# Output phases with X in other buffers and ternary weights prepared in the projection; late block work of the last scan on another timetable

**Trace summary.** How to read it: one execution, slowest core, us unless ns; L and a number is a source line. 1 busy time by engine, 2 the same in 40 slices (tenths; PEclk the granted TensorE clock), 3 DMA queues, 4 the chain that set the end, 5 groups by cost and what they waited for, 6 DMA issues and landing times.

```text
span 3381.4 us, 32670 instructions
## 1 busy us (share of the span) xinstructions
PE 3001.3 (89%) x9564; PEld 1764.1 (52%) x9564; DVE 2485.6 (74%) x2615; ACT 1624.2 (48%) x2939; POOL 1918.8 (57%) x978
## 2 busy tenths in 40 slices
PE   2699999899799999988999999889999888888788
PEld 1344444587455555864555557645555433333376
DVE  2546544344799997459999965599999499999835
ACT  1331422244577775235666642367777354544322
POOL 6133230000699995008999940199999289898700
PEclk9899999999899999998999999989999999899898
DMA  8423411397022223531222234212222334344252
GB/s 223 75 63 69 89 42 44 134 330 270 22 102 104 104 104 112 201 143 49 100 104 104 104 125 173 103 60 102 104 105 104 110 111 143 110 151 152 76 180 91
DMA packets 139946, 396.31 MB, mean 117 GB/s; under 512 B 15750, under 2 KB 31680, under 8 KB 127424
## 3 DMA queue, kind: packets, MB, share of 16 engines
q1 hardware_dynamic: 130624, 361.45, 30.4%
q0 software_dynamic: 9216, 33.56, 5.0%
HBM read 306.87 MB, written 88.08 MB: 117 GB/s over the span
## 4 chain that ended last, share of the span: by engine, by line
PE 23%; DVE 17%; POOL 9%; issue 8%; ACT 2%; DMA 1%; POOLq 0%; DVEq 0%; SPq 0%; ACTq 0%
DVE l_ps L1994 12%; PE l_ps L1486 12%; POOL l_dBu L1261 6%; DVE l_g L2008 4%; PE l_ps L1456 3%; PE l_ps L1410 3%; PE l_ps L1304 3%; PE l_ps L1367 1%; PE l_ps L1318 1%; POOL l_g L1245 1%; DMA l_w_out_rows<-in_w_out 1%; ACT l_ps L1740 1%; POOL l_s L1253 1%; POOL l_s L1279 0%; ACT L1747 0%
## 5 line engine op out<-in xcount | busy, mean ns | idle before, releaser
L1994 DVE TENSOR_TENSOR_SCAN l_ps<-l_ps,l_dBu 128x512 f32<-128x512 f32 x1024 | 1197.2, 1214 | 20.2 <-ACT l_ps L1740 12.3
L1261 POOL TENSOR_TENSOR l_dBu<-l_s,l_rep 128x2048 f32<-128x2048 f32 x256 | 1168.3, 4564 | 12.8 <-DVE l_ps L1994 12.3
L1456 PE MATMUL l_ps<-l_g,l_ident 128*128 128x512 f32 x1536 | 779.8, 633 | 179.3 <-DVE l_g L2008 178.4
L1740 ACT ACTIVATE l_ps<-l_s,l_cols 128x512 f32<-128x512 f32 x1024 | 684.7, 684 | 395.4 <-DVE l_g L2008 365.0
L2008 DVE TENSOR_TENSOR l_g<-l_ps,l_rep 128x1024 f32<-128x1024 f32 x512 | 626.6, 1224 | 36.6 <-DVE l_ps L1994 0.5
L1318 PE MATMUL l_ps<-l_Th,l_w_in_parts 128*128 128x512 f32 x1536 | 591.9, 442 | 0.1
L1456 PEld LDWEIGHTS l_ps<-l_g,l_ident 128*128 128x128 f32 x1536 | 296.5, 199 | 517.9 <-issue 282.9
L1253 POOL TENSOR_TENSOR l_s<-l_s,shared 128x512 f32<-128x512 f32 x64 | 81.6, 1275 | 647.2 <-DVE l_rep L1969 414.2
L1318 PEld LDWEIGHTS l_ps<-l_Th,l_w_in_parts 128*128 128x128 f32 x1536 | 288.6, 188 | 133.5 <-issue 78.7
L1245 POOL TENSOR_TENSOR l_g<-l_g 128x512 f32<-128x512 f32 x256 | 326.4, 1275 | 36.0 <-DVE l_g L2008 26.8
L1318 PE MATMUL l_ps<-l_Tl,l_w_in_parts 128*128 128x512 f32 x768 | 300.3, 391 | 0.0
(11 more groups left out here) (245 smaller groups left out, 4155.3 us busy)
## 6 DMA issues: line engine op xcount, KB each, us to landing
l_w_in_parts<-w_in_split SPq DMA_DIRECT2D x96, 1024.0 KB, 5.0
l_ring<-in_w_out SPq DMA_DIRECT2D x128, 256.0 KB, 3.1
l_w_out_rows<-in_w_out SPq DMA_DIRECT2D x48, 512.0 KB, 3.7
l_ring<-in_w_in SPq DMA_DIRECT2D x32, 512.0 KB, 5.4
w_in_split<-l_wh SPq DMA_DIRECT2D x32, 512.0 KB, 5.7
w_in_split<-l_wl SPq DMA_DIRECT2D x32, 512.0 KB, 6.8
gates<-l_sg_new SPq DMA_DIRECT2D x64, 256.0 KB, 2.0
l_sg_old<-gates SPq DMA_DIRECT2D x64, 256.0 KB, 2.7
```

Source lines behind the costliest of these rows:

```text
L1261: nc.gpsimd.tensor_tensor(dBu[:, q % 2, :, :], du[:, par, :].unsqueeze(1).to_broadcast([P, 4, BANK]), rep[:, 4 * q:4 * q + 4, :], ALU.mult)\
L1456: ins = nc.tensor.matmul(ps[:, YB, :], ident[:], g[:, p % 4, n, :], start=(at_ == 0 and n == 0), stop=False)
L1740: nc.scalar.activation(ps[:, HB + n % 4, :], delta[:, par, :], ACT.Exp, scale=column(j, A_0 + n))\
L1994: nc.vector.tensor_tensor_scan(ps[:, HB + n % 4, :], ps[:, HB + n % 4, :], dBu[:, (n // 4) % 2, n % 4, :], 0.0, ALU.mult, ALU.add)\
```

**Timings so far.**

| what | before |
|---|---|
| median of 3 runs | 3388.54 us (3383.86 to 3389.24) |
| profiled execution's own time | 3383.23 us |
| span in the profile | 3381.4 us, mean granted clock 0.957 |
| TensorE busy | 3001.3 us, 89% of the span |
| VectorE busy | 2485.6 us, 74% |
| GpSimd busy | 1918.8 us, 57% |
| ScalarE busy | 1624.2 us, 48% |
| output phase of unit 0, from its first product to the end of its feed-forward | 1348.63 to 1513.07 |
| the same of unit 1 | 2025.30 to 2176.35 |
| the same of unit 3 | 3223.36 to 3377.06 |
| scan of unit 3, first to last pair | about 2716 to 3203 |

**Computes.**

```python
# L1 mixer, for each batch row: D = 2048 channels, N = 16 states, L = 512 tokens
u, gate = split(hidden @ W_in.T)
u = silu(causal_conv4(u) + conv_b)
dt, Bm, Cm = split(u @ Wx.T);  each rms-normalised
delta = softplus(dt @ Wdt.T + dt_bias)
state = exp(delta * A) * state + (delta * u) * B        # scan over the tokens
y = (sum_n state * C + u * D_param) * silu(gate)
h = h + y @ W_out.T
# L1 feed-forward
w = ternary * scales            # groups of 128
h = h + layernorm(h) @ w.T
```

**Change tried.**

1. Output phases: the normalised blocks go to `Xn`, four buffers of which two are in `ring` and two in buffers of the next unit's input (before: four in `ring`). So the first two ternary weights can be written to `ring` while the projection runs (in its steps 11 and 12), and their loads are issued at step 8. Their high and low parts are also made earlier.
2. In the last output phase residual sum, statistics and normalisation go block by block instead of in three rounds over the four blocks.
3. The first two rows of y and W_out of the last phase are loaded to buffers of their own (`y2`, `w2`) at tile 14 of unit 3's scan.
4. The late block work has a new timetable: output steps at slots 1 to 5 and 8 to 13 (before 2 to 7 and 9 to 13), feed-forward at slots 25 to 29 (before 26 to 31), and the copies, statistics and turn one or two slots earlier.
5. In unit 3 `take_y` follows decay 7 instead of 4, softplus follows decays 3 to 6 instead of 5 to 8, the gating on GpSimd comes at quarter 3 instead of 2, and y is stored one tile later.

`MOVED` is 0, so all counts written with it have the values of before.

```diff
-OUT_AT = {2: (0,), 3: (1, 2), 4: (3,), 5: (4, 5), 6: (6,), 7: (7, 8), 9: (9, 10), 10: (11,), 11: (12, 13),
-          12: (14,), 13: (15,)}
-FFN_AT = {26: (16,), 27: (17, 18), 28: (19,), 29: (20, 21), 30: (22,), 31: (23,)}
-TURN_AT = 23
+MOVED = 0
+LATE_FROM = (0, 32, 64, 96)
+O_STEPS = (0, 2, 1, 2, 1, 2, 0, 0, 1, 2, 1, 2, 1, 1)
+TAKE_AT, STATS_AT, STD_AT, NORM_AT, TURN_AT, TURNED_AT = 17, 18, 21, 21, 22, 24
+FFN_FROM, F_STEPS, DONE_AT = 25, (1, 2, 1, 2, 2), 33
...
+        y2 = at("y_first_rows", 16 * KB, [P, 2, BANK], base=xT_at)
+        w2 = at("w_first_rows", 20 * KB, [P, 2, HID], base=xT_at)
+        Xn = [ring[:, 2, :], ring[:, 3, :], Hu[0], Hu[1]]
...
+        def y_row(K, j):
+            return y2[:, j, :] if K == LAST and j < 2 else yr[:, j % 2, :]
+
+        def w_row(K, j):
+            return w2[:, j, :] if K == LAST and j < 2 else wr[:, j % 4, :]
...
+                        if at_ == 0 and j == DT - 2:
+                            for n in range(2):
+                                sp.wait_ge(s_ys[n], 16 * (LAST * (DT // 2) + 1))
+                                sp.dma_start(y2[:, n, :], y_dram[LAST * DT + n, :, :]).then_inc(s_fin[n], 16)
+                                sp.dma_start(w2[:, n, :], a["w_out"][n, :, :]).then_inc(s_fin[n], 16)
+                        if at_ == 1 and j >= 2:
+                            keep_y(j - 2)
+                            gate_load(LAST, j, j % 2)
...
+                    if j == 8:
+                        tern_loads(0)
+                        tern_loads(1)
...
-                        if q == 2 and early >= 1:
+                        if q == (3 if K == LAST else 2) and early >= 1:
                             gated(j - 1, 1 - par, half - (1 - par))
...
-                        if n == 4 and early >= 1:
+                        if n == (7 if K == LAST else 4) and early >= 1:
                             take_y(j - 1)
-                        if 5 <= n < 9 and not last:
-                            softplus(K, j + 1, 1 - par, n - 5)
+                        s0 = 3 if K == LAST else 5
+                        if s0 <= n < s0 + 4 and not last:
+                            softplus(K, j + 1, 1 - par, n - s0)
...
+                    if j in (11, 12):
+                        ternary(j - 11)
...
+                if more:
+                    for n in range(len(order)):
+                        residual(n)
+                    for n in range(len(order)):
+                        residual_norm(n)
+                    for n in range(len(order)):
+                        if n >= 2:
+                            dve.wait_ge(s_xt, x0 + 2 * (n - 2) + 2)
+                        normalised(n)
                     for t in range(2):
                         low_tile(t, x0 + 2 * t, N_PAIR[t], Tl, Th, s_Tl)
+                    low_ffn(0)
...
+                    for n in range(len(order)):
+                        low_x(n, x0 + 8)
+                    low_ffn(1)
+                else:
+                    residual(0)
+                    residual_norm(0)
+                    for n in range(1, 4):
+                        residual(n)
+                        residual_norm(n)
+                        normalised(n - 1)
+                    low_x(0, x0)
+                    normalised(3)
+                    low_x(1, x0)
+                    low_ffn(0)
+                    low_x(2, x0)
+                    low_x(3, x0)
+                    low_ffn(1)
```

More of the change, by code:

```diff
@@ L761, with late_plan, put, blocks @@
 STEPS = DT + KT
-OUT_AT = {2: (0,), 3: (1, 2), 4: (3,), 5: (4, 5), 6: (6,), 7: (7, 8), 9: (9, 10), 10: (11,), 11: (12, 13),
-          12: (14,), 13: (15,)}
-FFN_AT = {26: (16,), 27: (17, 18), 28: (19,), 29: (20, 21), 30: (22,), 31: (23,)}
-TURN_AT = 23
+MOVED = 0
[3 more added lines that the diff above has]
+FFN_FROM, F_STEPS, DONE_AT = 25, (1, 2, 1, 2, 2), 33
+LATE_BLOCKS = [(LATE - 1, t) for t in range(4 - MOVED, 4)] + [(LATE, t) for t in range(4)]
+LATES = len(LATE_BLOCKS)
+def late_plan():
+    steps, at = {}, {}
+    def put(slot, name, b):
+        at.setdefault(slot, []).append((name, b))
+    for b, s0 in enumerate(LATE_FROM):
+        n = b * STEPS
+        for s, count in [(s0 + k, c) for k, c in enumerate(O_STEPS)] + \
+                        [(s0 + FFN_FROM + k, c) for k, c in enumerate(F_STEPS)]:
+            steps[s] = steps.get(s, ()) + tuple(range(n, n + count))
+            n += count
+        assert n == (b + 1) * STEPS
+        put(s0 + len(O_STEPS) - 1, "summed", b)
+        put(s0 + TAKE_AT, "take", b)
+        put(s0 + STATS_AT, "stats", b)
+        put(s0 + STD_AT, "std", b)
+        put(s0 + NORM_AT, "norm", b)
+        put(s0 + TURN_AT, "turn", b)
+        put(s0 + TURNED_AT, "turned", b)
+        put(s0 + FFN_FROM + len(F_STEPS) - 1, "ffn", b)
+        put(s0 + DONE_AT, "done", b)
+    return steps, at
+LATE_STEPS, LATE_EVENTS = late_plan()
+def blocks(K):
+    return range(4 - MOVED) if K == LATE - 1 else range(4)
 HALVES = 8
@@ L984, in norms_late, with tiles_before, po_before, pf_before @@
         def norms_late(K):
[L986 to L991, removed]
+            return LATES if K == LAST else 0
+        def tiles_before(I):
+            return 4 * I - (MOVED if I >= LATE else 0)
+        def po_before(I):
+            return I * (DT - 1) + tiles_before(I)
+        def pf_before(I):
+            return I * (KT - 1) + tiles_before(I)
+        def late_events(slot, *names):
+            return [(name, b) for name, b in LATE_EVENTS.get(slot, ()) if name in names]
         def tiles(engine, body, first, last):
@@ L1108, in late_h, with keep_y @@
                         sp.wait_ge(s_lts, tb * 16)
-                    sp.dma_start(Htb, rows(h_dram, LATE, tb)).then_inc(s_lth, 16)
+                    sp.dma_start(Htb, rows(h_dram, *LATE_BLOCKS[tb])).then_inc(s_lth, 16)
                 def late_out(tb):
                     sp.wait_ge(s_lt4, tb + 1)
-                    sp.dma_start(rows(out, LATE, tb), Htb).then_inc(s_lts, 16)
+                    sp.dma_start(rows(out, *LATE_BLOCKS[tb]), Htb).then_inc(s_lts, 16)
+                def keep_y(j):
+                    sp.wait_ge(s_y, LAST * DT + j + 1)
+                    sp.dma_start(y_dram[LAST * DT + j, :, :], u[:, j, :]).then_inc(s_ys[j % 2], 16)
                 def last_transfers(j):
-                    m, tb, part = LAST * DT + j, j // 4, j % 4
-                    steps = late_steps(j)
+                    m = LAST * DT + j
                     if j < DT - 2:
@@ L1122, in last_transfers @@
                         sp.dma_start(w_dt[:], a["w_dt"][j + 2, :, :]).then_inc(s_wdt, 16)
[L1123 to L1138, removed]
+                    for at_ in range(8):
+                        slot = j * 8 + at_
+                        for _, b in late_events(slot, "done"):
+                            late_out(b)
+                            if b + 1 < LATES:
+                                late_h(b + 1)
+                        for n in LATE_STEPS.get(slot, ()):
+                            late_w(2 * n + HALVES)
+                            late_w(2 * n + HALVES + 1)
+                        for _, b in late_events(slot, "turn"):
+                            if b + 1 < LATES:
+                                late_y(b + 1)
+                        if at_ == 0 and j == DT - 2:
[6 more added lines that the diff above has]
+                            gate_load(LAST, j, j % 2)
                 if K == LAST:
@@ L1420, in late_work @@
                 def late_work(j, at_):
[L1422 to L1434, removed]
+                    slot = j * 8 + at_
+                    for n in LATE_STEPS.get(slot, ()):
+                        late_step(n)
+                    for name, b in late_events(slot, "summed", "turn", "ffn"):
+                        if name == "summed":
+                            pe.wait_ge(s_lth, 16 * (b + 1))
+                            late_residual(s_lto)
+                        elif name == "turn":
+                            pe.wait_ge(s_ltx, b + 1)
+                            for k in range(KT):
+                                ins = nc.tensor.transpose(sums[:, P * k:P * k + P], Xtb[:, P * k:P * k + P], ident[:])
+                            ins.then_inc(s_ltt, 1)
+                        else:
+                            late_residual(s_ltf)
                 def y_sums(j, par, half, early, last, K=K, more=more):
@@ L1476, in _, with split_products @@
                 I = phase(K)
-                def split_products(parts, w, first, last, done, order, free=None):
-                    for t in order if last else range(4):
+                def split_products(parts, w, first, last, done, order, free=None, K=K):
+                    for t in [t for t in (order if last else range(4)) if t in blocks(K)]:
                         if free:
@@ L1510, in _, with summed @@
                 x0 = norms_before(K)
+                order = [t for t in H_ORDER if t in blocks(K)]
```

(144 more changed lines are left out.)

104 lines of the change are left out of this document (33 added, 71 removed).

**Predicted.** Time was set by unit 3's scan (VectorE nearly packed, TensorE also on unit 2's late products), the hand-over and the turns; 3.5 + 6.4 + 2 + 6 + 5 = 23 us off 3388.5 gave 3366 us, between 3354 and 3381.

**After the run.** Change in run time: +0.66%.

The changed kernel takes 3409.53 us (3406.54 to 3412.85, 4 runs) beside 3388.07 us before: ratio 1.0066, 95% interval 1.0048 to 1.0083. It is slower by 21.5 us; forecast were 22 us less.

A forecast was written before the change was run, and what follows sets the result against it.

The forecast's parts named there:

- The hand-over's first rows: Hand-over from unit 3's last tile to the output projection: ScalarE's 6.43 us wait for first rows goes, 6.4 us gained.
- Earlier late steps in the last tile: Last tile of unit 3's scan: late steps start and end one or two slots earlier, 3.5 us gained.
- The turns from projection to feed-forward: Output phases: ternary products and first weights' low part leave the turn; 2 us in unit 3, 6 us in units 0 and 1.
- The scan of unit 3: Unit 3's scan: spread late steps give time back; later copy and earlier softplus wait also counted; 5 us gained.
- The rival named in the prediction: Unit 3: softplus at third decay holds ScalarE behind backlogged TensorE, 3 us in 16 tiles, about 3418 us; slower 0.05.

**Why the prediction was wrong.**

The prediction summed five gains to 23 us and gave 3366 us; the kernel took 3409.5 us, slower than the 3388.1 us of before. The main cause is ScalarE's order in unit 3: softplus, which waits for TensorE's delta product, now stands behind decay 3, and the y copy, which TensorE waits for, behind decay 7. With these two and the gating put back and all else kept, the kernel took 3344.7 us, 64.9 us less, and unit 3's scan went from 527.7 to 469.0 us.

1. **The hand-over's first rows, 6.4 us: right.** The two pairs of rows loaded ahead let TensorE start 4.0 us after the y copy instead of 10.5 us: 6.5 us.
2. **Earlier late steps in the last tile, 3.5 us: did not come.** From the last VectorE product to the y copy it was 11.35 us before and 11.1 after. With copy, softplus and gating put back it is 9.6 us (3179.11 to 3188.69), so about half of the term is there without the moves. That the moves cost it because TensorE entered its last tile late is likely, but not shown.
3. **The turns from projection to feed-forward, 2 us in unit 3 and 3 us each in units 0 and 1: right.** 1.7 us was measured from the first projection product on, and 29.0 to 25.6, twice, is 3.4 us each.
4. **The scan of unit 3, counted as 5 us gained: the step that failed.** It lost 41.5 us. The prediction saw that the later copy starts TensorE's sums later and that softplus waits earlier, put no price on either, and set both off against the new timetable as if each were a delay. It looked at VectorE's waits for late decays (12.3 us before, 17.2 after); the loss came through VectorE's waits for TensorE's sums, 0.5 us before and 44.3 after. The two moves close one ring: last sum of a tile, delta product, softplus, decays 4 to 7, y copy, first sum of the next tile. Before, the copy stood next to the wait, so TensorE got its bank back about as soon as its last sum was done (0.8 us of waits in all); now four parts of softplus and four decays lie between, and TensorE stood idle for the copy 3.7 to 6.5 us in each of 15 tiles, 82.5 us in all. That costs most where TensorE has no time to give, in the tiles with unit 2's late steps. In one such tile the delta products came 33.5 us apart, and 27.9 us without a break of TensorE's once copy, softplus and gating were put back, the same matmuls between them. In tiles without late steps they came 30.7 us apart and, put back, 29.4 to 30.6: there the ring cost next to nothing.
5. **The rival named in the prediction was a part of the cause, with a chance of 0.05.** It had softplus, moved to decay 3, hold ScalarE behind a late TensorE, at 3 us in each of 16 tiles, 48 us net of all else in the scan, and 3418 us for the kernel. The scan lost 41.5 us net, so number and sign came out close, but not by that mechanism alone: with the early softplus as the only one of the three moves the kernel took 3365.4 us, 20.7 us over the 3344.7 without any, and with the late copy and gating but not softplus 3377.2, 32.5 us over. That 48 was so close is in part luck. The row that should have raised the chance is that of ScalarE's 42.3 us of waits for TensorE before the copy, with 5.5 us as the longest: it shows TensorE's last sum often ending after decay 4, so a softplus wait moved ahead of decay 4 meets the same lateness plus the delta product.
6. **The timetable was underrated.** Alone it is worth 23.0 us: 3344.7 us with it and 3367.7 without, positions as before in both. ScalarE's wait before the y copy fell from 43.9 to 6.5 us, so TensorE now mostly finishes a tile's sums before ScalarE asks; that this comes from the empty slots 6 and 7 is read from the plan, as no run changed them alone. And the block's normalisation on VectorE takes 1.09 us instead of 2.38, four times. The loss from the two moves hid this gain: 41.5 us net in the scan is about 59 lost (527.7 against 469.0) and 17 to 18 gained.

How the loss divides between the two moves depends on the order of taking them back: from the changed kernel, softplus alone gives 32.3 us, the copy with the gating 44.2, all three 64.9. The gating by itself costs little: with it kept late and the other two put back the ratio to before was 0.9897 (0.9881 to 0.9914), against 0.9874 (0.9858 to 0.9891), a difference of 6 to 8 us that is not clear of noise. The move of the store of y to one tile later stayed in all these runs; it wasn't tried apart.

With all three positions and the timetable as before, what is left of the change (first rows, later store of y, X buffers, ternary weights in the projection, block-by-block order) measured 3367.7 us, 20.5 us under before, where the prediction's terms for it sum to 14.4 us. The profiled executions of the two lie 14.5 us apart, so the other 6 us need no cause beyond the spread between executions of one kernel.

**What to carry to other kernels.**

When an instruction that waits for engine A and one that releases engine A stand in the same in-order stream, what lies between them can become idle time of A in every round: here it did, and it cost most in the rounds in which A had no time to spare. Put the release as early as its data allow and the wait as late as its consumer allows. Moving a copy later because its engine is often found waiting there can only help if nothing that waits for the same engine is left in front of it, and if the other engine doesn't need the copy to go on; here the late copy, with the gating, cost 32.5 us with softplus left where it was. Look at the engine that pays, too: only ScalarE's and GpSimd's order was changed, and the time was lost in VectorE's waits for TensorE. Work slipped between the steps of a tight loop may be best kept out of the last slots of a round, where the ring closes; the timetable that did so gained 23.0 us, but it changed other things too.

**What the runs showed of the hardware.**

The same VectorE instruction (a tensor_scalar of 128x1024 fp32 in SBUF) took 2.69 us in one slot and 1.09 us in the slot before it. Timeline of the kernel before, then of the new timetable with the positions put back:

```profile
2918.65 4.52 POOL L1261 TENSOR_TENSOR l_dBu<-l_s,l_rep 128x2048 f32<-128x2048 f32 x1
...
2921.02 2.69 DVE L1985 TENSOR_SCALAR l_xT<-l_xT,l_mv,l_rstd 128x1024 f32<-128x1024 f32 x1
```
```profile
2790.01 1.26 POOL L1324 TENSOR_TENSOR l_s<-l_s,shared 128x512 f32<-128x512 f32 x1
...
2790.73 1.09 DVE L2084 TENSOR_SCALAR l_xT<-l_xT,l_mv,l_rstd 128x1024 f32<-128x1024 f32 x1
2791.43 1.51 POOL L1316 TENSOR_TENSOR l_g<-l_g 128x512 f32<-128x512 f32 x1 [0.16 <-POOL l_s L1324]
```

In the first, GpSimd's product runs to 2923.17 and VectorE's ends 0.54 us later, at 2923.71; in the second GpSimd's ends at 2791.27 and VectorE's 0.55 us later, at 2791.82. In both VectorE ends about 0.55 us after GpSimd let go, whatever its start. The same holds for all 32 of these instructions in the eight kernels of this document: they took 0.80 to 2.69 us, and each ended 0.54 to 0.56 us after the GpSimd tensor_tensor that was running when it began. GpSimd's next product, begun 0.39 us before VectorE's end, took 1.51 us there; the median of its kind in that kernel is 1.27. The Trainium skill, "SBUF — State Buffer", section "Who interferes with whom", says that a VectorE instruction in a 2-port mode, which tensor_scalar can enter, and a GpSimd instruction block each other fully for the whole instruction, and that the one that starts first wins; the traces agree. No run here moved this instruction alone, so its share in the timetable's gain (four times 1.3 us, 5.2 us) is read from the durations, not shown by experiment.

TensorE's granted clock over unit 3's scan follows its breaks: 0.91 before, 0.87 after, 0.93 with copy, softplus and gating put back. In the changed kernel a sum of four matmuls took 2.83 us behind an idle time of 3.69 us, and 1.88 us where TensorE hadn't stopped. The granted clock there was 1.00 up to the sum's start at 2753.13, 0.77 from there to 2755.00, 0.50 (the lower level, 1.2 GHz) from 2755.00 to 2757.50, and 0.99 from there to 2760.00. So this break cost about 1.8 us more than its length.
